# Two-choice expert routing in a graph attention kernel: a separate routing stage and sorted rows, against choices made per few tiles and rows in padded slots

**Profile.** How to read it: one execution, slowest core, us unless ns; L and a number is a source line. 1 busy time by engine, 2 the same in 40 slices (tenths; PEclk the granted TensorE clock), 3 DMA queues, 4 the chain that set the end, 5 groups by cost and what they waited for, 6 DMA issues and landing times.

```text
span 193.4 us, 3938 instructions
## 1 busy us (share of the span) xinstructions
PE 137.0 (71%) x1075; PEld 126.9 (66%) x1076; DVE 138.1 (71%) x474; ACT 87.3 (45%) x207; POOL 74.0 (38%) x114
## 2 busy tenths in 40 slices
PE   0183299999989938658155999999989989992000
PEld 0141299888888937536044999999979988991000
DVE  2787968799999886588957437867868858881043
ACT  1129689989999622053502324545434232412000
POOL 1520003111311165349738777775324241327231
PEclk9999669999999995858955559999999999998555
DMA  4999898885554433000002258994028996001285
GB/s 121 298 396 281 252 353 304 252 249 158 151 156 141 127 108 108 28 8 5 0 7 56 54 160 251 278 306 138 15 62 216 284 324 207 14 27 42 67 232 147
DMA packets 36412, 30.88 MB, mean 160 GB/s; under 512 B 2738, under 2 KB 34350, under 8 KB 36392
## 3 DMA queue, kind: packets, MB, share of 16 engines
q1 hardware_dynamic: 34248, 27.58, 46.9%
q0 software_dynamic: 1408, 2.83, 4.9%
q10 hardware_dynamic: 736, 0.23, 0.5%
HBM read 27.86 MB, written 2.77 MB: 158 GB/s over the span
## 4 chain that ended last, share of the span: by engine, by line
PE 56%; DVE 19%; DMA 7%; POOL 5%; issue 4%; ACT 4%; DVEq 2%; SPq 1%; POOLq 0%; ACTq 0%
PE bank L943 15%; PE bank L949 14%; PE bank L845 12%; PE bank L836 6%; DMA x_sb<-in_x_dram 3%; DVE soft L1137 2%; DMA pT<-expert_rows 2%; PE bank L931 2%; POOL expert_rows L632 2%; DMA xg<-xh_rows,src_i 1%; DVEq L376 1%; DVE xh L1179 1%; DVE col_oh L1217 1%; SPq L498 1%; POOL ohsum L585 1%
## 5 line engine op out<-in xcount | busy, mean ns | idle before, releaser
L1263 DVE TENSOR_SCALAR hidden<-bank,b1T 128x88 f32<-128x88 f32 x128 | 33.8, 305 | 13.9 <-PE bank L943 10.2
L943 PE MATMUL bank<-xT,w_ring 128*128 128x88 f32 x256 | 41.6, 288 | 1.8 <-DVE hidden L1263 1.6
L949 PE MATMUL bank<-hidden,w_ring 128*128 128x88 f32 x256 | 41.0, 285 | 0.0
L943 PEld LDWEIGHTS bank<-xT,w_ring 128*128 128x128 f32 x256 | 36.7, 207 | 2.8 <-issue 2.7
L949 PEld LDWEIGHTS bank<-hidden,w_ring 128*128 128x128 f32 x256 | 35.7, 202 | 0.2
L845 PE MATMUL bank<-hx,pT 128*128 128x129 f32 (+1 forms) x242 | 33.8, 293 | 0.0
L632 POOL DMA_INDIRECT expert_rows<-relu_s,dst_i x22 | 21.3, 967 | 31.5 <-ACT relu_s L754 29.1
L845 PEld LDWEIGHTS bank<-hx,pT 128*128 128x128 f32 (+1 forms) x242 | 31.3, 201 | 0.4 <-ACT pT L697 0.2
L572 POOL TENSOR_TENSOR rstd<-ve,neg_half 128x1 f32<-128x1 f32 (+1 forms) x11 | 7.2, 653 | 49.1 <-DVE ve L1153 49.1
L625 POOL DMA_INDIRECT xg<-xh_rows,src_i x22 | 21.6, 980 | 9.2 <-issue 5.5
L836 PE MATMUL bank<-identf,soft 128*128 128x128 f32 (+1 forms) x121 | 17.9, 292 | 9.8 <-ACT b1T L724 6.8
(11 more groups left out here) (142 smaller groups left out, 170.9 us busy)
## 6 DMA issues: line engine op xcount, KB each, us to landing
w_ring<-in_L_ffn_W_dram SPq DMA_DIRECT2D x64, 256.0 KB, 4.4
adj_sb<-in_adj_dram SPq DMA_DIRECT2D x10, 677.0 KB, 6.7
xh_rows<-xh SPq DMA_DIRECT2D x10, 64.0 KB, 2.4
pT<-expert_rows SPq DMA_DIRECT2D x2, 320.0 KB, 3.7
x_sb<-in_x_dram SPq DMA_DIRECT2D x2, 256.0 KB, 4.3
adj_sb<-in_adj_dram SPq DMA_DIRECT2D x1, 391.4 KB
pT<-expert_rows SPq DMA_DIRECT2D x2, 192.0 KB, 3.9
xg<-xh_rows,src_i POOLq DMA_INDIRECT x22, 3.3
```

Of the source, the lines that this page charges most:

```text
L943: last = pe.matmul(h_bank[hb][:, c * CAP:(c + 1) * CAP], w1_ring[:, s, c * P:(c + 1) * P], xT[:, w, :], start=True, stop=True)
L949: last = pe.matmul(y_bank[yb][:, 0:CAP], w2_ring[:, s, c, :], hidden[:, slot, c, :], start=(c == 0), stop=(c == HC - 1))
L1263: dve.tensor_scalar(hidden[:, slot, c, :], h_bank[hb][:, c * CAP:(c + 1) * CAP], b1T[:, c, bass.ds(e, 1)], 0.0, ALU.add, ALU.max).then_inc ...
```

**Timings so far.**

| quantity | value |
|---|---|
| median of 3 executions | 194.03 us (191.74 to 205.73) |
| profiled execution, its own time | 195.16 us |
| its span in the trace | 193.4 us |
| mean granted TensorE clock, share of full | 0.853 |
| busy: TensorE / VectorE / ScalarE / GpSimd | 137.0 / 138.1 / 87.3 / 74.0 us |
| HBM traffic | 27.86 MB read, 2.77 MB written |

**Computes.**

```python
def _L0_gnn_ref(h, adj, a):
    wh1 = h @ a[:D, :]
    wh2 = h @ a[D:, :]
    e = jax.nn.leaky_relu(wh1 + wh2.T, negative_slope=alpha)
    att = jnp.where(adj > 0, e, NEG_INF)
    att = jax.nn.softmax(att, axis=1)
    return att @ h
...
def _L0_ffn_ref(x, Wr, br, W1, b1, W2, b2):
    logits = xf @ Wr + br
    topk_logits, topk_idx = jax.lax.top_k(logits, TOP_K)
    gates = jax.nn.softmax(topk_logits, axis=1)
    combine = jnp.zeros((T, E), xf.dtype).at[jnp.arange(T)[:, None], topk_idx].add(gates)
    for e in range(E):
        h = jax.nn.relu(xf @ W1[e] + b1[e])
        y = h @ W2[e] + b2[e]
        out = out + combine[:, e:e + 1] * y
...
x = x + _L0_gnn_ref(_layernorm(x, axis=-1), adj, L0_gnn_a)
x = x + _L0_ffn_ref(_layernorm(x, axis=-1)[None], ...)[0]
```

**Change tried.** Experts are chosen, ranked and placed in batches of one or two tiles from the fourth step of attention on (`choose`, then `place` one step later, with rank matmuls into one bank between). Every pair of experts owns 144 fixed slots of a padded array in DRAM, the even expert counting up from the first and the odd one down from the last, so the position needs no counts of other experts. GpSimd scatters each token's normalised row twice, with token number, gates and slot in four more columns, two indirect DMAs for every tile; the array is filled with a blank row first. After the last scatter 36 tiles are loaded in four plain DMAs. The expert stage has fixed windows of 96 columns and no copy of windows; it transposes 36 tiles in and 36 back, VectorE adds the second bias as it copies the result, and `meta` works out the rows' targets and gates from the columns carried along. GpSimd scatters 36 tiles at the end, and the final loads are issued from two queues. The one-hot inversion, the gather and the bias matmuls of the routing stage are gone, and the expert loop is written out.

```diff
...
-CAP = 88
...
+PAIR = 144
+CAP = 96
+TOP = PAIR - CAP
...
-        xh2_dram = nc.dram_tensor("xh2_rows", [N, D], F32, kind="Internal").ap()
-        y_dram = nc.dram_tensor("expert_rows", [2 * NP, D], F32, kind="Internal").ap()
...
+        padded = nc.dram_tensor("padded_rows", [MT * P, ROW], F32, kind="Internal").ap()
+        y_dram = nc.dram_tensor("expert_rows", [2 * NP + MT * P, D], F32, kind="Internal").ap()
...
-        CHOICES = {8: slice(0, 5), 9: slice(5, 8), 11: slice(8, 10), 12: slice(10, 11)}
...
+        CHOICES = {4: (0, 2), 6: (2, 4), 8: (4, 6), 9: (6, 7), 10: (7, 8), 11: (8, 9), 12: (9, 10), 13: (10, 11)}
...
+        GROUPS = ((0, 3), (3, 9), (9, 18), (18, MT))
+        META_AT = {1: 0, 5: 1, 11: 2, 19: 3}
...
+        def tiles_for(j):
+            return -(-PAIR * (j + 1) // P)
+
+        def last_pair_of(m):
+            return (P * m + P - 1) // PAIR
+
+        def tokens_at(e):
+
+            return 0 if e < 0 else tiles_for(min(e // 2 + 1, JP - 1))
+
+        def back_at(e):
+
+            return sum(2 * last_pair_of(m) + 4 <= e for m in range(MT))
...
+            sp.wait_ge(blank_ready, 2)
+            sp.dma_start(padded.rearrange("(m p) c -> p m c", p=P),
+                         blank[:, :].unsqueeze(1).to_broadcast([P, MT, ROW])).then_inc(blank_out, 16)
...
-                if has(t - 2):
-
-                    sp.wait_ge(xh2_ready, t - 1)
-                    n = rows_of(t - 2)
-                    sp.dma_start(xh2_dram[bass.ds((t - 2) * P, n), :], xh2[0:n, par, :]).then_inc(xh2_out[par], 16)
...
+            sp.wait_ge(scattered, 16 * 2 * NT)
+            for g, (m0, m1) in enumerate(GROUPS):
+                sp.dma_start(xg[:, m0:m1, :], padded[m0 * P:m1 * P, :].rearrange("(m p) c -> p m c", p=P)
+                             ).then_inc(xg_in[g], 16)
...
-                for e in sorted(range(AHEAD, E, 2), key=last_in_slot):
-
-                    sp.wait_ge(y_ps, last_in_slot(e) + 2)
-                    load_weights(slot_of(e) // 2, e)
-
-            sp.wait_ge(y_out, 16 * RT)
-            for g, (t0, t1) in enumerate(SUMS):
-                n = rows_of(t0)
-                for k in range(2):
-                    sp.dma_start(y2[0:n, k, t0:t1, :], y_dram.rearrange("(k t p) d -> p k t d", k=2, p=P)[0:n, k, t0:t1, :]
+                for j in range(WPAIRS, JP):
+                    sp.wait_ge(y_ps, 2 * (j - WPAIRS) + 2)
+                    load_weights(j % WPAIRS, 2 * j)
+                for i in range(OUTS):
+                    sp.wait_ge(y_out[i], 16 * MT // OUTS)
+                for g, (t0, t1) in enumerate(SUMS):
+                    n = rows_of(t0)
+                    sp.dma_start(y2[0:n, 0, t0:t1, :], y_dram[0:NP, :].rearrange("(t p) d -> p t d", p=P)[0:n, t0:t1, :]
                                  ).then_inc(y2_in[g], 16)
...
+            def count_choices(t0, t1):
+                pool.wait_ge(oh_ready, t1)
+                link(pool.tensor_tensor(ohsum[:, t0:t1, :], oh[:, 0, t0:t1, :], oh[:, 1, t0:t1, :], ALU.add))
+                for u in range(t0, min(t1, NT - 1)):
+                    if u:
+                        pool.wait_ge(ohcum_ready, u)
+                    pool.tensor_tensor(ohcum[:, u + 1, :], ohcum[:, u, :], ohsum[:, u, :], ALU.add).then_inc(ohcum_ready, 1)
+
+            def scatter(t0, t1):
+                pool.wait_ge(rows2_ready, t1)
+                for u in range(t0, t1):
+                    n = rows_of(u)
+                    for k in range(2):
+                        pool.indirect_dma_start(padded, bass.IndirectOffsetOnAxis(ap=slot_i[0:n, k, u:u + 1], axis=0),
+                                                rows2[0:n, u, :], None).then_inc(scattered, 16)
...
-                    if t in CHOICES and CHOICES[t].stop < NT:
-
-                        ts = CHOICES[t]
-                        pool.wait_ge(oh_ready, ts.stop)
-                        link(pool.tensor_tensor(ohsum[:, ts, :], oh[:, 0, ts, :], oh[:, 1, ts, :], ALU.add))
-                        for u in range(ts.start, ts.stop):
-                            if u:
-                                pool.wait_ge(ohcum_ready, u)
-                            pool.tensor_tensor(ohcum[:, u + 1, :], ohcum[:, u, :], ohsum[:, u, :],
-                                               ALU.add).then_inc(ohcum_ready, 1)
+                if t - 1 in CHOICES:
+                    count_choices(*CHOICES[t - 1])
+                if t - 2 in CHOICES:
+                    if t - 2 == min(CHOICES):
+                        pool.wait_ge(blank_out, 16)
+                        pool.wait_ge(tok_made, 1)
+                    scatter(*CHOICES[t - 2])
...
-            pool.wait_ge(src_ready, 1)
-            for m in range(RT):
-                if m >= GSLOTS:
-                    pool.wait_ge(xT_ps, m - GSLOTS + 1)
-                pool.indirect_dma_start(xg[:, m % GSLOTS, :], None, xh2_dram,
-                                        bass.IndirectOffsetOnAxis(ap=src_i[:, m:m + 1], axis=0)
-                                        ).then_inc(xg_in[m % GSLOTS], 16)
...
+            count_choices(*CHOICES[12])
+            scatter(*CHOICES[11])
+            scatter(*CHOICES[12])
+            scatter(*CHOICES[13])
+
+            general = take_general(pool)
+            with pool.If(general < 1):
+                for m in range(MT):
+                    if m == GROUPS[group_of(m)][0]:
+                        pool.wait_ge(meta_ready, group_of(m) + 1)
+                    pool.wait_ge(rows_ready, m + 1)
+                    pool.indirect_dma_start(y_dram, bass.IndirectOffsetOnAxis(ap=dst_i[:, m:m + 1], axis=0),
+                                            y_rows[:, m % OUTS, :], None).then_inc(y_out[m % OUTS], 16)
...
+                for e in range(E + 6):
+                    for m in range(tokens_at(e - 1), tokens_at(e)):
+                        tokens(m)
+                    for m in range(back_at(e - 1), back_at(e)):
+                        rows(m)
+                for i in range(OUTS):
+                    act.wait_ge(y_out[i], 16 * MT // OUTS)
+                for g, (t0, t1) in enumerate(SUMS):
+                    n = rows_of(t0)
+                    act.dma_start(y2[0:n, 1, t0:t1, :], y_dram[NP:2 * NP, :].rearrange("(t p) d -> p t d", p=P)[0:n, t0:t1, :]
+                                  ).then_inc(y2_in[g], 16)
...
+            def ranks(t0, t1):
+
+                g = t1 - t0
+                pe.wait_ge(oh_ready, t1)
+                needs(pe, ohcum_ready, t1 - 1)
+                needs(pe, rank_read, t0)
+                where = rank_bank[:, t0 % 8 * E:(t0 % 8 + g) * E]
+                pe.matmul(where, ones_f[0:1, :], first_slot[0:1, :].unsqueeze(1).to_broadcast([1, g, E]), start=True, stop=False)
+                pe.matmul(where, before[:, :], oh[:, 0, t0:t1, :], start=False, stop=False)
+                pe.matmul(where, before[:, :], oh[:, 1, t0:t1, :], start=False, stop=False)
+                pe.matmul(where, ones_bf[:, :], ohcum[:, t0:t1, :], start=False, stop=True).then_inc(rank_ps, g)
...
+                if t - 1 in CHOICES:
+                    if t - 1 == min(CHOICES):
+                        pe.wait_ge(const_made, 10)
+                    ranks(*CHOICES[t - 1])
...
+            ranks(*CHOICES[12])
+            ranks(*CHOICES[13])
+            pe.wait_ge(rank_read, NT)
+            total = rank_bank[:, 0:E]
+            pe.matmul(total, ones_bf[:, :], oh[:, 0, NT - 1, :], start=True, stop=False)
+            pe.matmul(total, ones_bf[:, :], oh[:, 1, NT - 1, :], start=False, stop=False)
+            pe.matmul(total, ones_bf[:, :], ohcum[:, NT - 1, :], start=False, stop=True).then_inc(counts_ps, 1)
...
+                for e in range(E + 6):
+                    if e < E:
+                        if e == 0:
+                            for m in range(tokens_at(0)):
+                                tokens(m)
+                        first_layer(e)
+                    if 2 <= e < E + 2:
+                        second_layer(e - 2)
+                    for m in range(tokens_at(e), tokens_at(e + 1)):
+                        tokens(m)
+                    for m in range(back_at(e - 1), back_at(e)):
+                        back(m)
...
+            def place(t0, t1):
+
+                ts = slice(t0, t1)
+                n = rows_of(t1 - 1)
+                dve.wait_ge(gexp_ready, t1)
+                added = steps.tick(dve.tensor_scalar(gden[0:n, ts], ge[0:n, ts], 1.0, None, ALU.add))
+                dve.wait_ge(rank_ps, t1)
+                for u in range(t0, t1):
+                    m = rows_of(u)
+                    for k in range(2):
+                        ins = dve.scalar_tensor_tensor(picked[0:m, k, u % 2, :], iota_e[0:m, :], exp2[0:m, k, u:u + 1],
+                                                       ranks_of(u)[0:m, :], ALU.is_equal, ALU.mult,
+                                                       accum_out=signed[0:m, k, u:u + 1])
+                        if u == t1 - 1 and k == 1:
```

(200 more changed lines are left out.)

766 lines of the change are left out of this document (219 added, 547 removed).

**Predicted.** Limits in turn: VectorE in steady attention, 26.3 us of routing and gather, TensorE in the expert stage. 4 + 3 - 2.6, about 4.5 us over 194, gave 198.5 us, between 189 and 207.

**Effect.** Run time went up by 4.7%.

| quantity | before | after |
|---|---|---|
| median of all executions | 198.53 us (191.74 to 205.73, 4 executions) | 201.99 us (201.40 to 202.29, 4 executions) |
| profiled execution, its own time | 195.16 us | 202.29 us |
| its span | 193.4 us | 200.4 us |
| busy: TensorE / VectorE / ScalarE / GpSimd | 137.0 / 138.1 / 87.3 / 74.0 us | 134.4 / 137.8 / 75.9 / 78.8 us |
| HBM traffic, read / written | 27.86 / 2.77 MB | 28.85 / 6.92 MB |

The change makes the kernel slower: ratio 1.0468, 95% interval 1.0354 to 1.0582.

A forecast was written before the change was run, and what follows sets the result against it.

The forecast's parts named there:

- the tail: After the last expert matmul: two result scatters left instead of four, saving 2.6 us.
- the first term: Start of the experts: first expert matmul near 110 us instead of 105.8, 4 us later than before.
- The second term: Expert stage: 28 more transposes cost about 3 us; wider windows cost nothing.
- The end of attention: Before the last mask step: three choices and two placements, about 8.5 us against 3.67; attention ends some 5 us later.
- The gap behind attention: Attention's end to first expert matmul: the last dozen or so of 22 scatters, landing, then loading the padded tiles.
- the new small operations that were to give this back: Expert stage, VectorE: new small operations about give back the register loads saved.
- The case named for a faster kernel: Last scatter issued within 10 us of attention's end, experts start near 101 us, kernel 190 us; faster had chance 0.22.

**Why the prediction had the direction and missed the size.**

The forecast was 198.5 us, 2.3% slower, within 189 to 207; the kernel took 201.99 us, 4.7% slower. The sum put the start of the experts 4 us later, the expert stage 3 us longer and the tail 2.6 us shorter. Measured were 9.6 us later, 1.5 us shorter and 1.0 us shorter, together the 7.0 us by which the profiled spans differ. So the step that failed is the first term, the start of the experts: 4 us were put down for it, and it measured 9.6. Of the 5.4 us by which it was missed (115.4 us instead of about 110), about 3.2 lie in attention, where the forecast put the waits that the new operations bring at nothing, and 2.2 in the gap behind it. The second term had the wrong sign, which hid 4.5 us of the miss; the tail's miss of 1.6 us added to it. That the direction came out right rests on the first term alone.

**The main cause.** GpSimd issues 22 scatters into the padded array, at best one every 1.27 us, on one in-order queue that also holds the counts (of choices per expert, from which TensorE makes the ranks that give each row its slot) and the pow operations (the root that the normalisation of each tile needs), which TensorE and VectorE wait for. Fourteen of the 22 are issued after attention's last matmul, back to back until 108.8 us, and with the landing and the reload (2.6 us each) the experts start at 115.4 us instead of 105.8. The removed routing and gather had taken 26.3 us from attention's end to the first expert matmul; what stands there now takes 27.7 us, so that nothing was gained there to set against attention's ending 8.1 us later.

The price per scatter shows it. With one scatter per tile instead of two, which leaves out the rows of the second choice, the kernel took 194.6 us, 7.4 us less and no longer to be told from the kernel before; attention ended no earlier (88.3 us against 87.7), and the gap fell from 27.5 to 20.1 us. The last four scatters then waited for VectorE's placements, so this saving is less than eleven scatters cost. With three per tile the kernel took 216.6 us, 14.6 us more for eleven scatters, of which each takes 1.27 us from its start to the next, or 1.67 us with the last tile's 74 rows. It is the issuing, and not the moving of bytes, that fills the stretch: from 88.12 to 108.79 us the DMA engines were busy for a mean share of only 0.14, with 43 GB/s.

**The end of attention, forecast 5 us later: too small, by the waits.** Attention's last matmul came 8.1 us later. The forecast counted the work of small choices and placements on VectorE, and that was about right: the three choices ahead of the last mask step (VectorE's masking of the last tile) take 1.4 to 1.5 us each and the two placements 1.5 us each, 7.4 us, where 8.5 were forecast. It left out 6.0 us of waits in the same steps: 2.9 us for ranks whose counts stood on GpSimd, 2.2 us for logits (the scores for the choice) behind the delayed TensorE, 0.9 us for the pow operation. TensorE was delayed twice over: it stood idle for 3.61 us ahead of the second pair's ranks, and then ran at the half level, with a granted clock of 0.50 from 71.0 to 76.0 us. The kernel before had 4.2 us in these steps, 3.67 for its choice and a wait of 0.51; with the 0.8 us by which the mask steps were late at 43 us already, this makes up the 9.9 us by which the last mask step came later. With the counts moved ahead of the pow operation in GpSimd's queue the mask step came 3.35 us earlier, which shows where part of the waits came from; but the kernel gained only 1.6 us, since the scatters behind attention stay. Taking the small batches out of attention does not help while the scatters wait for them: with the choices in the four late batches of the kernel before, the last mask step came 10.0 us earlier and the kernel took 209.7 us, 7.7 us more, as all scatters then began after 83.7 us.

**The gap behind attention, forecast about 25.5 us (from 84.5 to 110): close, at 27.7.** Where the forecast had put about a dozen scatters behind attention there were 14, and one pow operation and three pairs of counts among them add 2.3 us.

The Trainium skill, on its page "DMA: Bandwidth & Descriptors", section "Issuing engine by pattern", names GpSimd as the engine for indirect transfers. The traces agree as far as they go: all 22 scatters and the 36 of the results are on that engine.

**The expert stage, forecast 3 us longer: 1.5 us shorter.** The 28 additional transposes, 0.11 us each at the full clock (granted clock 1.00, 2.4 GHz), are 3.1 us as forecast, and windows of 96 columns cost what those of 88 did, 0.45 us for four instructions. Two gains were not in the sum. First, TensorE's waits between the first and the last expert matmul fell from 1.8 to 0.2 us; the loads of positions into registers (1.11 us each on VectorE's queue, which TensorE's next first layer waited for) went, and the new small operations that were to give this back hardly held TensorE. Second, the clock. These are rows of the stretches at the beginning of the expert stage, before and then after (span, length, busy time of TensorE, of its loads, of VectorE, ScalarE and GpSimd with counts of instructions, granted clock, DMA share, GB/s):

```profile
104.48:116.20 11.72, 11.72 (x74) 11.62 (x72) 5.07 (x21) 3.66 (x15) 8.98 (x10) 0.50 0.36 100
116.20:121.00 4.80, 4.80 (x46) 4.80 (x45) 3.88 (x15) 1.88 (x8) 3.58 (x5) 0.99 0.90 256
```

```profile
102.60:114.00 11.40, 0.00 (x0) 0.00 (x0) 0.90 (x7) 0.00 (x0) 4.97 (x5) 0.50 0.24 58
114.06:120.70 6.64, 6.49 (x29) 6.00 (x30) 3.07 (x16) 1.01 (x4) 0.00 (x0) 0.50 1.13 303
120.70:122.00 1.30, 1.30 (x14) 1.30 (x13) 0.90 (x4) 0.30 (x2) 0.00 (x0) 1.00 0.39 71
```

Before, TensorE worked 11.7 us at the half level (0.50, 1.2 GHz) before the clock rose; after, although it had been idle for 11.4 us, only 6.6 us. Half of the difference, some 2.5 us, is saved. 3.1 - 1.6 - 2.5 is -1.0 us, and -1.5 was measured; the other 0.5 us is not accounted for. Why the clock rose sooner is not shown, and the forecast had no term for it, so the sign of this stage could not come out of its sum.

**The tail, forecast 2.6 us shorter: 1.0.** Three scatters of results are issued after the last expert matmul, where two were forecast and four stood before, and the final loads start 1.8 us sooner after the last matmul (5.27 instead of 7.05 us). From the start of the loads to the end the kernel takes 0.7 us longer than before, with the sums now on VectorE alone.

**The case named for a faster kernel, 190 us, did not come about**: it needed the last scatter to be issued within 10 us of attention's end, and it was issued 19.8 us after it (107.45 against 87.7). What remains argued and not shown is how the 9.6 us divide between the scatters and VectorE's chain of small operations. By place they are 8.1 us in attention and 1.4 us behind it; but with half the scatters the late ones waited for VectorE, so the two limits lie close together, and no run takes away VectorE's work alone.

**What to carry to other kernels.**

An indirect DMA has a price on the queue of the engine that issues it (here 1.27 us for 128 rows, while the DMA engines were busy for a share of 0.14); count the issues, see how many can start before the stage that feeds them is over, and put the rest on the path. Small operations that other engines wait for should not share an in-order queue with a run of such issues: look for every wait of the other engines that is released by that queue, not only for the run's end. Spreading a stage over the steps of an earlier one is priced at the earlier stage's limiting engine, and there the waits that the new operations bring cost nearly as much as their work (here 6.0 us beside 7.4 us).

**What the runs showed of the hardware that was not expected.**

A GpSimd operation of 0.55 us took 1.93 us when it started 0.03 us after a VectorE operation on two SBUF operands. This is the timeline of both engines in the changed kernel, first a step in which GpSimd was ahead, then the step in which it was not:

```profile
46.52 0.55 POOL L461 TENSOR_TENSOR rstd<-ve,neg_half 128x1 f32<-128x1 f32 x1 [4.12 <-DVE ve L880]
```

```profile
52.54 1.56 DVE L896 SCALAR_TENSOR_TENSOR low<-adj_sb,aw_bc 128x1354 f32<-128x1354 int32 x1
52.57 1.93 POOL L461 TENSOR_TENSOR rstd<-ve,neg_half 128x1 f32<-128x1 f32 x1 [5.51 <-DVE ve L880]
```

In the first case VectorE's mask operation began at 46.60 us, 0.08 us after GpSimd's; in the second GpSimd's ended 0.4 us after VectorE's. The Trainium skill's page "SBUF — State Buffer", section "SBUF: two separate sides", says that the two engines share a port pair as an exclusive lock, held for the whole instruction by whoever starts first; on VectorE's side it counts among these an operation with two SBUF inputs. The rows agree with that: 1.93 us is about what is left of the 1.56 us plus the 0.55 us of the operation itself (2.1 us, less some overlap). So does a third case, in which GpSimd began 0.86 us after VectorE and took 1.13 us, where the same sum gives 1.24 (VectorE's 1.55 us from 67.18, GpSimd from 68.04). This makes the order of two operations 0.1 us apart worth 1.4 us (1.93 less 0.55) to whoever waits for the pow operation.
